# Adjacency one-hots split over GpSimd, VectorE and ScalarE; last layer's gathers eight deep, their indices cast by VectorE

### Which function is being tuned?

```python
def _L1_gnn_ref(x, edge_index, edge_weight, W0, b0, W1, b1):
    row, col, w = _gcn_norm(edge_index, edge_weight, x.shape[0])
    h = _ssgc_propagate(x, row, col, w)      # ten times: segment_sum(w * h[col], row)
    ...
def _L2_gnn_ref(...):
    neigh = jax.ops.segment_sum(x[src], dst, num_segments=n_dst)
    ...
def _L3_gnn_ref(indices, features, e_r, ...):
    h_trans = features @ Watt_w.T + Watt_b
    e_raw = jnp.sum(h_trans[dst] * jnp.tanh(h_trans[src] + e_r), axis=-1, keepdims=True)
    e_ij = leaky_relu(e_raw * scaling)
    max_score = jax.ops.segment_max(e_ij, dst, ...)
    exp_e = jnp.exp(e_ij - max_score[dst])
    alpha = exp_e / (segment_sum(exp_e, dst)[dst] + 1e-09)
    h_neigh = segment_sum(features[src] * alpha, dst)
    ...
```

### What was edited?

In the adjacency stage GpSimd makes three of a batch's four weighted one-hots, with the steps' destination and weight copied to a small tile one batch ahead; VectorE makes the fourth, and the four destination one-hots in one operation; ScalarE copies its source one-hot to bf16 in place of VectorE's comparison. In the last layer the gathers have eight slots in place of four, the loops are unrolled eight times, and VectorE casts the indices six tiles ahead.

```diff
-HEAD, UNROLL = 8, 4
+HEAD, UNROLL, DEEP, AHEAD = 8, 4, 8, 6
-def pipeline(eng, body, last):
+def pipeline(eng, body, last, unroll=UNROLL):
...
 # adjacency
-        step_dst, step_w, step_src = (q.sb(n, [P, NS]) for n in ("dst", "w", "src"))
+        step_dw, step_src = q.sb("dst_w", [P, NS, 2]), q.sb("src", [P, NS])
+        scal = q.sb("scalars", [P, 2, SU, 2])
...
+            @block.gpsimd
+            def _(pool):
+                def take(n, u):
+                    nc.gpsimd.tensor_copy(scal[:, u % 2], step_dw[:, bass.ds(n * SU, SU), :]).then_inc(s_scal, 1)
+                def body(n, u):
+                    if not isinstance(n, int) or n + 1 < SB:
+                        take(n + 1, u + 1)
+                    if later(n, SLOTS):
+                        pool.wait_ge(s_mm, n - SLOTS + 1)
+                    pool.wait_ge(s_scal, n + 1)
+                    pool.sem_inc(s_go_pool, 1)
+                    for j in range(1, SU):
+                        ins = nc.gpsimd.tensor_scalar(wd[:, u, j, :], iota[:], scal[:, u % 2, j, 0:1],
+                                                      scal[:, u % 2, j, 1:2], ALU.is_equal, ALU.mult)
+                    ins.then_inc(s_wd, 1)
+                    pool.wait_ge(s_wd, n + 1)
...
             def _(act):
                     nc.scalar.activation(os_[:, u], dist[:], ACT.Relu, bias=1.0, scale=-1.0).then_inc(s_osa, 1)
                     act.wait_ge(s_osa, n + 1)
+                    nc.scalar.copy(os_b[:, u], os_[:, u]).then_inc(s_osb, 1)
...
             def _(dve):
+                    if hot:
+                        dst = step_dw[:, bass.ds(n * SU, SU), 0:1].to_broadcast([P, SU, P])
+                        nc.vector.tensor_tensor(od_b[:, u], dst, names, ALU.is_equal)
+                        at = bass.ds(n * SU, 1)
+                        nc.vector.tensor_scalar(wd[:, u, 0, :], iota[:], step_dw[:, at, 0], step_dw[:, at, 1],
+                                                ALU.is_equal, ALU.mult).then_inc(s_hot, 1)
                     for j in range(SU):
-                        if hot:
-                            at = bass.ds(n * SU + j, 1)
-                            nc.vector.tensor_scalar(od_b[:, u, j, :], iotab[:], step_dst[:, at], None, ALU.is_equal)
-                            nc.vector.tensor_scalar(os_b[:, u, j, :], iotab[:], step_src[:, at], None, ALU.is_equal)
-                            ins = nc.vector.tensor_scalar(wd[:, u, j, :], iota[:], step_dst[:, at], step_w[:, at],
-                                                          ALU.is_equal, ALU.mult)
-                            if j == SU - 1:
-                                ins.then_inc(s_hot, 1)
                         if add:
...
             def _(pe):
                     pe.wait_ge(s_hot, n + 1)
+                    pe.wait_ge(s_osb, n + 1)
...
                     pe.wait_ge(s_osa, n + 1)
+                    pe.wait_ge(s_wd, n + 1)
...
 # kgat_edges; every pipeline(...) of it gets DEEP as unroll
-        idx = q.sb("idx", [P, 4, GT], I32)
-        ns = q.sb("ns", [P, 4, GT, 2 * F + 1])
+        idx = q.sb("idx", [P, DEEP, GT], I32)
+        ns = q.sb("ns", [P, DEEP, GT, 2 * F + 1])
...
             def _(pool):
                 def fetch(n, u):
-                    if later(n, 4):
-                        pool.wait_ge(s_agg, n - 3)
-                    nc.gpsimd.tensor_copy(idx[:, u, :], meta[:, bass.ds(n * GT, GT), 0]).then_inc(s_idx, 1)
+                    if later(n, DEEP):
+                        pool.wait_ge(s_agg, n - DEEP + 1)
                     pool.wait_ge(s_idx, n + 1)
...
             def _(dve):
+                def take_rows(n, u):
+                    nc.vector.tensor_copy(idx[:, u, :], meta[:, bass.ds(n * GT, GT), 0]).then_inc(s_idx, 1)
...
                         nc.vector.tensor_tensor(th[:, u % 2], ns[:, u, :, 0:F], er[:, u % 4], ALU.add).then_inc(s_add, 1)
+                    if live(i + AHEAD):
+                        take_rows(i + AHEAD, (u + AHEAD) % DEEP)
...
+                for n in range(AHEAD):
+                    take_rows(n, n)
```

More of the change, by code:

```diff
@@ L809, in _ @@
                     nc.scalar.activation(neg[:], neg[:], ACT.Exp).then_inc(s_exp, 1)
-HEAD, UNROLL = 8, 4
-def pipeline(eng, body, last):
+HEAD, UNROLL, DEEP, AHEAD = 8, 4, 8, 6
+def pipeline(eng, body, last, unroll=UNROLL):
     for i in range(HEAD):
[L818 to L824, removed]
+        body(i, i % unroll)
+    rounds = (NG - 1 - HEAD) // unroll
+    with eng.Fori(HEAD // unroll, HEAD // unroll + rounds) as r:
+        for u in range(unroll):
+            body(r * unroll + u, u)
+    for i in range(HEAD + rounds * unroll, last + 1):
+        body(i, i % unroll)
 def live(n):
@@ L1154, in step_records @@
 @own_semaphores
-def step_records(nc, S, k, step_dst, step_w, step_src):
+def step_records(nc, S, k, step_dw, step_src):
     meta, ident, part, step_tile, src_base = (k[n] for n in ("meta", "ident", "part", "step_tile", "src_base"))
@@ L1215, in _ @@
                     dve.wait_ge(s_out, i + 1)
-                    nc.vector.tensor_copy(step_dst[:, lo:lo + n], ps_o[:, 1, 0:n])
-                    nc.vector.tensor_copy(step_w[:, lo:lo + n], ps_o[:, 2, 0:n])
+                    nc.vector.tensor_copy(step_dw[:, lo:lo + n, 0], ps_o[:, 1, 0:n])
+                    nc.vector.tensor_copy(step_dw[:, lo:lo + n, 1], ps_o[:, 2, 0:n])
                     nc.vector.tensor_tensor(step_src[:, lo:lo + n], ps_o[:, 0, 0:n], src_base[:, lo:lo + n],
@@ L1236, in adjacency @@
         q = Ctx(nc, st, "adj_")
-        step_dst, step_w, step_src = (q.sb(n, [P, NS]) for n in ("dst", "w", "src"))
-        step_records(nc, k, step_dst, step_w, step_src)
+        step_dw, step_src = q.sb("dst_w", [P, NS, 2]), q.sb("src", [P, NS])
+        step_records(nc, k, step_dw, step_src)
+        scal = q.sb("scalars", [P, 2, SU, 2])
         wd = q.sb("wd", [P, SLOTS, SU, P])
@@ L1245, in adjacency @@
         ps = q.ps("ps", [P, SLOTS, SU, 2, P])
-        s_clear, s_hot, s_osa, s_dist, s_mm, s_sum = (S("adj_" + n) for n in (
-            "sums_cleared", "onehots", "os_act", "dist", "product", "sum"))
-        s_go_sp, s_go_act = S("adj_go_sp"), S("adj_go_act")
+        s_clear, s_hot, s_scal, s_wd, s_osa, s_osb, s_dist, s_mm, s_sum = (S("adj_" + n) for n in (
+            "sums_cleared", "onehots", "scalars", "wd", "os_act", "os_bf16", "dist", "product", "sum"))
+        s_go_sp, s_go_act, s_go_pool = S("adj_go_sp"), S("adj_go_act"), S("adj_go_pool")
         s_st = [S(f"adj_stored{u}") for u in range(SLOTS)]
@@ L1272, in adjacency @@
         with nc.Block() as block:
+            @block.gpsimd
[14 more added lines that the diff above has]
+                    pool.wait_ge(s_wd, n + 1)
+                take(0, 0)
+                for i in range(SLOTS):
+                    body(i, i)
+                with pool.Fori(1, SB // SLOTS - 1) as r:
+                    for u in range(SLOTS):
+                        body(r * SLOTS + u, u)
+                for i in range(SB - SLOTS, SB):
+                    body(i, i % SLOTS)
             @block.scalar
@@ L1295, in _ @@
                 dve.wait_ge(s_clear, 1)
+                names = iota[:].rearrange("p (o n) -> p o n", o=1).to_broadcast([P, SU, P])
                 def body(n, u):
@@ L1794, in kgat_edges, with fetched @@
              "go_pool", "go_dve", "go_sp", "go_pe"))
-        s_ns, s_er, s_hd, s_dl = ([S(f"kgate_{n}{u}") for u in range(4)] for n in ("ns", "er", "hd", "dl"))
+        s_er, s_hd, s_dl = ([S(f"kgate_{n}{u}") for u in range(4)] for n in ("er", "hd", "dl"))
+        s_ns = [S(f"kgate_ns{u}") for u in range(DEEP)]
         def loaded(eng, sem, n, u, each):
-            eng.wait_ge(sem[u], (n - u) * (4 * each) + 16 * each)
+            eng.wait_ge(sem[u % 4], (n - u % 4) * (4 * each) + 16 * each)
+        def fetched(eng, n, u):
+            eng.wait_ge(s_ns[u], (n - u) * (16 * GT // DEEP) + 16 * GT)
         with nc.Block() as block:
@@ L1807, in load @@
                         sp.wait_ge(s_mask, n - 3)
+                    u = u % 4
                     sp.sem_inc(s_go3, 1)
@@ L1817, in body @@
                     if live(i + 1):
-                        load(i + 1, (u + 1) % 4)
+                        load(i + 1, u + 1)
                 load(0, 0)
-                pipeline(sp, body, NG - 2)
+                pipeline(sp, body, NG - 2, DEEP)
             @block.gpsimd
@@ L1833, in fetch @@
                             in_offset=bass.IndirectOffsetOnAxis(ap=idx[:, u, j:j + 1], axis=0)).then_inc(s_ns[u], 16)
[L1835 to L1839, removed]
+                pipeline(pool, fetch, NG - 1, DEEP)
             @block.scalar
@@ L1871, in body @@
                         nc.scalar.mul(fifth[:, u % 2, :], ps_s[:, u % 2, :], 0.2 * scale).then_inc(s_fifth, 1)
-                pipeline(act, body, NG + 1)
+                pipeline(act, body, NG + 1, DEEP)
             @block.tensor
@@ L1905, in body @@
```

(20 more changed lines are left out.)

### What does the profiler show before the change?

The page is one execution under the profiler, slowest core; times in us unless marked ns, Lnnn a source line. Parts: engine busy times, 40 slices in busy tenths (PEclk is TensorE's granted clock), DMA queues, the critical chain, the costliest instruction groups (busy, mean ns, idle before and its releaser), DMA issues. The chain is left out here.

```text
span 8573.9 us, 143891 instructions
## 1 busy us (share of the span) xinstructions
PE 6617.9 (77%) x32563; PEld 4272.2 (50%) x32672; DVE 5258.8 (61%) x15804; ACT 2515.3 (29%) x5657; POOL 3760.5 (44%) x4332
## 2 busy tenths in 40 slices
PE   3777777389999999999956666666888777777777
PEld 2677767245555555555535555553333324555554
DVE  6444444288888888888869999992010113444443
ACT  1000000133333333333314444440000003444443
POOL 0588888267777777777600000000000005666664
PEclk9655566589999999999965555558999887877786
DMA  4122222632232333223304444447777473444445
GB/s 150 29 42 42 42 41 42 54 95 85 85 86 83 87 84 86 85 84 87 81 26 135 135 135 135 135 135 304 283 279 294 161 192 102 114 110 107 109 113 71
DMA packets 1110310, 974.07 MB, mean 114 GB/s; under 512 B 472217, under 2 KB 995754, under 8 KB 1088609
## 3 DMA queue, kind: packets, MB, share of 16 engines
q1 hardware_dynamic: 891617, 668.16, 26.0%
q0 software_dynamic: 122880, 258.93, 12.5%
q10 hardware_dynamic: 95744, 46.16, 1.9%
HBM read 715.81 MB, written 256.22 MB: 113 GB/s over the span
## 5 line engine op out<-in xcount | busy, mean ns | idle before, releaser
L1827 POOL CAST kgate_idx<-meta 128x4 int32 (+1 forms) x220 | 43.0, 195 | 2921.9 <-POOLq L86 2813.9
L576 POOL DMA_INDIRECT edge_records<-place_rec,place_placei x800 | 1034.9, 1294 | 418.0 <-issue 414.3
L938 POOL DMA_INDIRECT gate_glr<-gat_gl,gate_idx x880 | 1053.0, 1197 | 237.2 <-issue 221.1
L1831 POOL DMA_INDIRECT kgate_ns<-kgat_nodes,kgate_idx x880 | 852.4, 969 | 387.7 <-issue 202.5
L1140 DVE CUSTOM_DVE_ANT_0 gate_junk<-gate_b,gate_mask 128x512 bf16<-128x512 f32 x1320 | 874.8, 688 | 129.3 <-PE gate_b L1030 128.8
L1476 PE MATMUL prop_ps<-prop_ab,prop_g 128*64 128x512 f32 (+1 forms) x3500 | 747.7, 567 | 153.4 <-DMA prop_ab<-adjacency 146.6
L1035 PE MATMUL gate_a<-gate_msg,gate_oh 128*128 128x390 f32 x1760 | 711.0, 506 | 117.6 <-DVE gate_msg L1129 117.6
L1332 PE MATMUL adj_ps<-adj_os,adj_wd 128*128 128x128 f32 x2816 | 710.5, 434 | 0.0
L1022 PE MATMUL gate_s<-gate_oht,gate_grb 128*128 128x512 f32 x1320 | 677.5, 595 | 0.0
L1279 ACT ACTIVATE adj_dist<-iota,adj_src 128x128 f32<-128x128 f32 x1408 | 449.8, 390 | 745.2 <-DVE adj_sum L1318 684.5
L1318 DVE SCALAR_TENSOR_TENSOR adj_sum<-adj_sum,carry,adj_ps 128x256 f32<-128x256 f32 x1408 | 654.9, 465 | 0.5
(11 more groups left out here) (319 smaller groups left out, 12461.9 us busy)
## 6 DMA issues: line engine op xcount, KB each, us to landing
prop_ab<-adjacency SPq DMA_DIRECT2D x169, 1600.0 KB, 7.6
adjacency<-adj_sum SPq DMA_DIRECT2D x1056, 128.0 KB, 2.1
kgate_dlrow<-kgate_dst_by_tile SPq DMA_DIRECT2D x220, 256.0 KB
adjacency<-adj_sum ACTq DMA_DIRECT2D x352, 128.0 KB, 2.1
gate_grb<-gat_gr SPq DMA_DIRECT2D x220, 192.0 KB, 2.5
sagee_rows<-adjacency SPq DMA_DIRECT2D x25, 1600.0 KB, 12.4
edge_records<-empty SPq DMA_DIRECT2D x1, 30192.0 KB, 104.7
kgate_er<-edge_records SPq DMA_DIRECT2D x220, 128.0 KB
```

The lines of the kernel that those rows point to most:

```text
L576: nc.gpsimd.indirect_dma_start(out=rec_dram, out_offset=bass.IndirectOffsetOnAxis(ap=placei[:, u, j:j + 1], axis=0), in_=rec[:, u, j, :], ...
L938: nc.gpsimd.indirect_dma_start(out=glr[:, u, j, :], out_offset=None, in_=gl_dram, in_offset=bass.IndirectOffsetOnAxis(ap=idx[:, u, j:j + 1 ...
L1831: nc.gpsimd.indirect_dma_start(out=ns[:, u, j, 0:2 * F], out_offset=None, in_=nd_dram, in_offset=bass.IndirectOffsetOnAxis(ap=idx[:, u, j: ...
```

### How long did it take before?

| what | value |
|---|---|
| median of 3 runs | 8556.23 us (8541.93 to 8562.81) |
| profiled execution | 8575.71 us, span 8573.9 us |
| granted TensorE clock, mean | 0.786 |
| TensorE / VectorE / ScalarE / GpSimd busy | 77% / 61% / 29% / 44% of the span |
| adjacency stage | about 4450 to 5830 us |
| last layer's edge stage | about 7125 to 8520 us |

### What was expected?

ScalarE was to bound adjacency at 3.35 us a batch, and a last-layer tile was put at 5.3 us, with GpSimd needing 5.2. Savings of 190 and 210 us, together 400 off 8556, gave 8155 us, range 8060 to 8270.

### Faster or slower?

Run time went down by 3.2%.

The changed kernel takes 8285.34 us, the median of 4 runs (8281.42 to 8293.23), against 8558.17 us for the kernel before in 4 runs. The ratio is 0.9675, with a 95% interval of 0.9662 to 0.9688. That is 273 us faster; 400 us had been forecast, and the time lies 15 us above the range.

A forecast was written before the change was run, and what follows sets the result against it.

The forecast's parts named there:

- Adjacency: 190 us forecast: Adjacency stage: a batch goes from 3.9 to 3.35 us, 0.55 us over 352 batches, 190 us saved.
- ScalarE ... needs 3.35 us and becomes the limit: Adjacency batch: squares 1.28, Relu 0.63, copy about 0.63 and an estimated 0.8 us make ScalarE the limit at 3.35 us.
- 0.8 us had been set for its waits, place load and issue: Adjacency batch: estimate for ScalarE's waits, place load and store issue, part of its 3.35 us.
- 2.9 us: Adjacency batch: VectorE's remaining work, four sums of about 0.5 us each plus 0.65 and 0.25 for the one-hots.
- 0.60 us: Adjacency: GpSimd's time for a 128x128 comparison, giving about 2.4 us a batch for three weighted one-hots, copy and waits.
- Last layer: 210 us forecast: Last layer: a tile goes from 6.25 to 5.3 us, 0.95 us over 220 tiles, 210 us saved.
- 5.2 was computed: Last layer: GpSimd, left with four gathers of 1.29 us with their gaps, needs 5.2 us a tile.
- 5.3 us a tile, for the chain of scores: Last layer: the chain through TensorE and ScalarE takes 4 to 5.6 us, so a tile was put at 5.3 us.
- the cast and the wait behind it: Last layer: the cast (0.2 us) and its wait (0.79 where an ordinary gap is 0.3) leave GpSimd.
- the free slot: Last layer: GpSimd's 0.4 us a tile of waiting for TensorE to free a slot goes away.
- The strongest way to slower: Adjacency: GpSimd's one-hots take 1.5 us or its traffic stretches VectorE's; 5.3 us a batch, 8840 us; slower: 0.03.

### Why the forecast missed its range: SyncE's store work was left out, and ScalarE's sum was too low

The prediction was faster by 400 us; the change is faster by 273 us. The direction was right, and so was the size of one of the two terms.

**Adjacency: 190 us forecast, 64 measured.** The step that failed read "ScalarE ... needs 3.35 us and becomes the limit". The comparison that led to it went through VectorE, GpSimd, ScalarE and TensorE and left out SyncE, which issues three of the four stores of a batch. Its register loads and issues are not counted as busy and stand in no group of the page. By line they read: three issues 0.56 us apart (1.5 us to the end of the third), then 0.88 us to load three places and 1.2 us to check and prepare them, 3.62 us a batch without a wait and 3.71 us on average with the loop's branch. That floor of 3.71 instead of 3.35 us is the main cause of the missing 126 us (0.36 us over 352 batches are 127).

The runs show the floor. With ScalarE's squares in one operation the kernel took 8286 us, with GpSimd's multiplication left out 8292, with both 8297: no gain. In the first and the last of these VectorE starts 0.16 to 0.24 us after SyncE's last store has landed, while the product that it needs had been over for 3.5 us or more. With all four stores on SyncE the kernel took 8393 us, 108 more, although ScalarE had its store taken away. With two of the stores on SyncE, two on ScalarE and both engines lightened it took 8094 us, 203 less than with the same kind of lightening and three stores on SyncE.

**ScalarE's own sum was low by the same amount.** 0.8 us had been set for its waits, place load and issue; 1.12 us on average pass from the end of its copy to its next square, and 0.06 between its operations. So it needs 3.71 us and not 3.35. In the changed kernel as it stands ScalarE is the link that the others wait for: in each of 81 batches (4900 to 5200 us) TensorE starts 0.24 to 0.28 us after ScalarE's copy of the same batch, and the stores that VectorE needs had landed 2.36 us before or earlier. The forecast named this engine rightly and mis-sized it. Had its work really been 3.35 us, SyncE would still have stopped the batch at 3.71, as the runs with a lighter ScalarE show.

That the two floors are equal need not be chance. ScalarE's load of one place took 0.29 us in the kernel before; in the changed kernel it falls within SyncE's load in all 81 batches and takes 0.47 on average. With 0.29 ScalarE would need an estimated 3.53 us. Whether each load delays the other, and whether relieving SyncE alone would gain anything, was not tried.

**The trace before had the warning.** VectorE's batch there was 3.9 us, without idle time. SyncE's was 3.89 us too, with no gap over 0.13 us between its instructions: 2.81 us beside the load, as in the changed kernel, and 1.09 us on average for the load, where the changed kernel has 0.91. It started its stores 0.12 to 0.41 us after the sums. So SyncE was full before the change, and the 0.18 us that a batch gained, 64 us in all, are what its load became shorter. Why it did is open.

**VectorE: "2.9 us" for what is left was 3.16.** Four sums back to back, each waiting for the one before, take 2.32 us, 0.58 each and not 0.5, and the two one-hot operations before them 0.69 and 0.34 to 0.39. With two of the stores on SyncE and ScalarE and GpSimd lightened, VectorE set the pace, at 3.16 us. It cost nothing in the changed kernel.

**GpSimd: "0.60 us" for a one-hot was 0.97.** The second operation adds 0.19 us (0.787 in the median; 0.596 with the comparison alone). The rest is one of three that runs into VectorE's one-hots. In the timeline of the changed kernel:

```profile
5006.00 1.39 POOL L1287 TENSOR_SCALAR adj_wd<-iota,adj_scalars 128x128 f32<-128x128 f32 x1 [0.45 <-PE adj_ps L1361]
```

It starts 0.06 us behind VectorE's 128x512 comparison of two SBUF operands (5005.94, 0.69 us) and takes 1.39 us, 0.6 more than its two followers. The Trainium skill, SBUF — State Buffer, section on SBUF's two separate sides, has VectorE operations with two SBUF inputs, against a GpSimd operation that reads SBUF, hold the port pair that both engines share for the whole instruction; the trace agrees (0.6 us lost beside an operation of 0.69). In the batch before, GpSimd's operation is even recorded as starting 0.03 us ahead of VectorE's, and still takes 1.31 us. This too cost nothing, as GpSimd with the comparison alone gave no time back; its one-hots lie ready 9.6 us before TensorE uses them.

**Last layer: 210 us forecast, 213.5 measured.** The steps held: GpSimd is full, the cast and the waits leave it, and a tile takes 4 x (0.985 + 0.305) = 5.16 us where 5.2 was computed. That 210 meets 213.5 is partly luck. From the first gather to the last the stage went from 1389 to 1135 us, 254 less: the forecast had allowed 5.3 us a tile, for the chain of scores, and it took 5.16. But from the last gather to the end it went from 59 to 100 us: near the end VectorE waited 32 us, in three waits, for edge records that SyncE loads, while the DMA engines were some 90% busy at 66 GB/s (8142 to 8200 us; 134 GB/s at 54% from 7500 to 8100). With four slots the stretch from the last gather to the end took 58 us; why eight lengthen it was not tried.

What did not hold is the split behind the forecast. The forecast gave the cast and the wait behind it 0.7 us a tile, some 150 us, and the free slot 0.4 us, some 90. With four slots and the cast on VectorE the kernel took 8441.9 us. The cast alone is worth 63 us (the last layer's 1448 us became 1385), and the eight slots, with the longer unroll and the earlier cast that go with them, 151 (1385 became 1235). A GpSimd that is ready sooner waits longer for a slot, 0.87 us a tile instead of 0.46, and depth turns that into time.

The strongest way to slower, one-hots of 1.5 us on GpSimd, did not come: the longest was 1.43 us, the mean 0.97.

### What carries over to other kernels?

Before work is taken off a busy engine, add up what each issuing queue does in a batch, its register loads and checks as well as its issues: these stand in no busy share, and here SyncE was as full as the engine at 3.9 us that was to be relieved. Then match the waits by batch: where an engine waits for two things in one place, the releaser that the profile names can be the one that was over long before (here by 3.5 us). The Trainium skill, DMA: Bandwidth & Descriptors, rules for kernel authors, says that spreading transfers over SP, ACT and GpSimd brings no bandwidth and saves only the sequencer's issue time; the runs here show how much that can be, 203 us for one store of four moved off SyncE (together with a lighter ScalarE). And when an engine that fills buffers is relieved, count the buffers with it: freed time turns into waiting for slots until there are more.

### What did the runs show of the hardware?

The load of places into a sequencer's registers, in the shortest cases: 0.28 us for one (ScalarE), 0.47 for two and 0.67 for three (SyncE), but 0.30 for four. In the median SyncE takes 0.70 us for two, 0.90 us for three (1.10 in the kernel before) and 0.31 us for four. Why four are so much cheaper than three was not tried.

A compare-and-multiply of 128x128 on GpSimd takes 0.787 us in the median, the comparison alone 0.596. The same comparison beside VectorE's 0.69 us operation took up to 1.15 us.

TensorE's granted clock in the last layer rose from 0.78 before to 0.93 after (7500 to 8100 us in both), with TensorE busy 83% of the time instead of 78%. In the adjacency stage it stayed at 0.50, the lower of its two levels, at 3.9, 3.7 and 3.16 us a batch, and TensorE was busy 61%, 64% and 75%.
